# First layer's batch 0: norm, routing and slots moved into the attention's last group of heads

## The chip, the core and the metric

The kernel runs on one core of a Trainium2 chip. The core has engines that work beside each other, each with its own instruction stream in order: PE (TensorE, matrix products and transposes into banks of PSUM), DVE (VectorE), ACT (ScalarE), POOL (GpSimd) and SP (SyncE, which here issues DMAs). They wait for one another by semaphores. The metric is the device time of one execution in microseconds, less is better.

## What is computed

Two layers over x of 4 batches x 1024 tokens x 128 channels, all float32. Only layer 0 matters here:

```python
h = adaln(x)                       # layer norm, scale and shift per batch
qkv = h @ W_attn; q, k = rope(q), rope(k)          # 16 heads of 8
y = softmax(causal(q k^T / sqrt(8))) @ v
x = x + gate * (y @ W_proj + b_proj)
h = adaln(x)                       # second norm of the layer
scores = softmax(h @ gate_w.T)     # 8 experts, the best 2 of each token
out = sum over the 2 experts of  score * (silu(g) * u) @ down_e
out = out + sigmoid(h @ seg.T) * shared(h)   # a shared expert, 352 wide
x = x + gate * out
```

Layer 1 is an S4 layer and a second mixture of experts; its code isn't touched.

## The kernel before

**Attention** (attention_phase). The 4 x 16 heads are 16 groups of four, `NQUAD`; group t has 27 items (`NTI`) of transposed scores, which PE writes into two places, tpa (two units) and tpb (one unit). ACT takes exponentials from them into `prob` (line 912), POOL masks the diagonal blocks (line 744), PE multiplies with the values into `ops` (line 878), ACT copies the sums to `osb` (line 898). Beside them runs work that is written out by hand in `PERIOD` and `LATE`: after item m of group t PE does the entries of `behind(t, m)`. Those that need a bank take one of the two banks `sps` in turn: PE waits (`acquire`) until DVE has freed the bank of the item before last, and DVE takes the banks in the same order (`ready`, `freed`, semaphore `s_free`). Entries are: S, scores whose row maxima DVE takes (line 569), for the next groups, so group 15 has none; MAXT, the maxima turned (808, 941, 943) and sent by SP as rows into the operands of the next group (705), which the group's first scores wait for; O0 and O1, the two halves of outputs turned (814) and divided (947, 952); V, value products, which need no bank; TURN s, half batch s of y turned (823, copy 958); PROJ s, its output projection (830), gated and added to x by DVE (966, 969). There are eight TURN and eight PROJ, placed from group 14, item 19, on. `(NQUAD, m)` stands for places behind the last group, where its last value products and O items are. Project 0 and 1 complete x of batch 0.

**Layer 0's routing** (route_parts), the next block, after all engines have ended the attention (line 708). For each batch of 8 tiles: statistics on DVE (98 to 106), square root on ACT (1489), normed rows on DVE into `w.h[0]` (1336 to 1345), turned by PE (1605), copied by ACT to hT, which is the memory of `w.v` (1502), logits with the turned router matrix (1614, 1351), best two experts (1354 to 1361), counts (1367, 1368), ranks by two matmuls (1620, 1621), weights and slots (1379 to 1398), and POOL scatters the rows, one indirect DMA for each tile and expert, into `xg` (1247). Batch b starts from the carry of b-1. The order on PE: router, batch 0, shared weights turned (1080, 1083), ranks 0; then for each b: the weights of experts 2b and 2b+1 turned (1076, 1083), first chunk of the shared expert for b (1585), batch b+1, the other two chunks and their down products (1596), ranks b+1. DVE: statistics 0, rows 0, statistics 1, experts 0, places 0, rows 1; then products of the shared expert (1308) around batch b+1 and rows b+2. ACT: root 0, copies, shared weights copied, exponentials 0; then as PE. SP loads the router (1214, 1216), the shared weights (1065, 1066) and the experts' (1060 to 1066). Half of the shared expert (`EARLY`) is done here, the rest between the expert tiles, which follow on the same PE (1896, 1904, 1921) as soon as a first wave of tables (batches 0 to 2 scattered) is there; POOL scatters their results (1791).

## Time and profile before

| | |
|---|---|
| median of 3 runs | 1142.19 us (1139.87 to 1143.62) |
| span of the profiled execution | 1139.4 us |
| PE, DVE, ACT, POOL busy | 84%, 72%, 62%, 40% of the span |
| attention, last group (505.2 to 530.9) | PE 25.64 of 25.70 us |
| layer 0's routing (540.2 to 629.4) | 89.2 us |
| expert tiles of layer 0 from | 629.4 us |

The time of the profiled execution outside its span is not given; the span runs from its first to its last instruction. A line of the timeline reads: start, duration, engine, line of the kernel, operation, output<-inputs, shapes, count of instructions merged; in brackets the idle time of the engine before it and what ended it. A busy PE is not PE at its peak, since the ends of matmuls are modelled. PE's clock has two levels, 2.4 GHz (1.00 in the column) and 1.2 GHz (0.50).

### The profile page before, as it was taken

Reading aid. Unit: us, or ns where it says so; the run is one execution under the profiler, and the core shown is the slowest. Engines: PE = TensorE matmul, PEld = TensorE weight load, DVE = VectorE, ACT = ScalarE, POOL = GpSimd, SP = SyncE. Lnnn points to the kernel's source line nnn. Section 1 sums busy time; section 2 is a strip of 40 time slices with the busy share of each in tenths; the row PEclk is TensorE's granted clock in tenths of the full one; section 3 lists DMA queues with packets and bytes.
Section 4 is the critical chain, followed back from the end, with each engine's and each line's share of the span. In section 5 each row is a group of like instructions: output and inputs, shape, how many; then the busy total and the mean of one; then the engine's idle time right before and its main releaser. Section 6 shows DMA issues by size and latency. Waiting matters only on the chain. (4 is left out here: it accounts for less than half of the span.)

```text
span 1139.4 us, 26868 instructions
## 1 busy us (share of the span) xinstructions
PE 952.8 (84%) x9021; PEld 620.4 (54%) x9021; DVE 820.3 (72%) x2061; ACT 701.6 (62%) x1465; POOL 456.0 (40%) x526
## 2 busy tenths in 40 slices
PE   4675699999999999998678899984867769999993
PEld 2342243334333333344455688874655558999991
DVE  5888889999999999965866555556585874644434
ACT  3695277787888777775464566664602656666660
POOL 5807221223321122221277756561200176775441
PEclk9886599999999999999688999997968766999996
DMA  7235202111111100000321332639056233342216
GB/s 211 75 121 183 94 32 74 39 39 40 55 52 46 40 30 30 2 2 1 89 71 52 98 83 73 192 92 298 2 150 169 63 101 95 82 107 72 66 52 228
DMA packets 102430, 96.90 MB, mean 85 GB/s; under 512 B 15181, under 2 KB 85672, under 8 KB 102296
## 3 DMA queue, kind: packets, MB, share of 16 engines
q1 hardware_dynamic: 88120, 75.16, 22.9%
q0 software_dynamic: 8640, 17.84, 4.6%
q10 hardware_dynamic: 5536, 2.18, 0.7%
q8 instruction: 76, 1.25, 0.5%
q14 instruction: 58, 0.48, 0.1%
HBM read 60.05 MB, written 34.82 MB: 83 GB/s over the span
## 5 line engine op out<-in xcount | busy, mean ns | idle before, releaser
L569 DVE TENSOR_REDUCE part<-sps 128x2 f32<-128x1024 f32 (+2 forms) x307 | 327.5, 1114 | 25.6 <-PE sps L557 14.0
L912 ACT ACTIVATE prob<-tpa 128x1024 f32<-128x1024 f32 (+1 forms) x208 | 192.8, 927 | 45.4 <-PE tpa L858 43.6
L744 POOL TENSOR_SCALAR_AFFINE_SELECT prob<-prob 128x512 f32<-128x512 f32 x128 | 80.5, 641 | 306.2 <-ACT prob L912 306.2
L1791 POOL DMA_INDIRECT yk<-yo,place x142 | 144.7, 1019 | 104.1 <-ACT yo L1820 85.5
L1247 POOL DMA_INDIRECT xg<-pair,slot x128 | 127.2, 994 | 91.5 <-DVE slot L1398 53.5
L878 PE MATMUL ops<-prob,vs 128*32 128x512 f32 (+3 forms) x1536 | 157.9, 498 | 0.1
L912 ACT ACTIVATE prob<-tpb 128x512 f32<-128x512 f32 (+1 forms) x224 | 126.8, 566 | 35.2 <-PE tpb L858 35.1
L550 PE MATMUL sps<-qk 48*128 48x512 bf16 (+2 forms) x734 | 133.0, 339 | 12.3 <-DVE part L569 8.3
L1910 PE MATMUL banks<-xT,y 128*128 128x128 f32 x852 | 109.1, 279 | 1.6 <-ACT y L1805 0.7
L1848 DVE COPY place<-xt 128x1 uint32<-128x1 uint32 x142 | 21.7, 153 | 115.7 <-ACT esg L1814 77.9
L1910 PEld LDWEIGHTS banks<-xT,y 128*128 128x128 f32 x852 | 102.8, 195 | 2.8 <-issue 2.0
L858 PE MATMUL tpa<-qk 50*128 50x512 bf16 (+3 forms) x512 | 85.8, 325 | 5.2 <-ACT prob L912 5.1
L858 PE MATMUL tpb<-qk 50*128 50x512 bf16 (+3 forms) x256 | 82.7, 343 | 2.9 <-DMA qk<-mrow 2.2
L550 PEld LDWEIGHTS sps<-qk 48*128 48x128 bf16 x734 | 41.4, 94 | 73.3 <-DVE part L569 50.2
L557 PE MATMUL sps<-half 64*128 64x128 bf16 x976 | 66.8, 207 | 0.0
L1904 PE MATMUL banks<-xT,up_at 128*128 128x128 f32 (+1 forms) x426 | 60.1, 277 | 7.9 <-ACT xT L1800 5.6
L858 PEld LDWEIGHTS tpa<-qk 50*128 50x128 bf16 x512 | 28.2, 94 | 69.3 <-ACT prob L912 61.1
L557 PEld LDWEIGHTS sps<-half 64*128 64x128 bf16 x976 | 51.9, 98 | 20.8 <-issue 2.0
L1820 ACT ACTIVATE yo<-banks,xt 128x128 f32<-128x128 f32 x142 | 52.2, 368 | 17.7 <-PE banks L1921 16.1
L1921 PE MATMUL banks<-down,y 128*128 (+1 forms) x426 | 59.1, 275 | 0.2 <-issue 0.2
L1814 ACT ACTIVATE esg<-banks 128x384 f32<-128x384 f32 x71 | 34.9, 491 | 38.0 <-PE banks L1910 37.5
L1904 PEld LDWEIGHTS banks<-xT,up_at 128*128 128x128 f32 (+1 forms) x426 | 52.0, 187 | 11.2 <-ACT xT L1800 7.0
(365 smaller groups left out, 1870.9 us busy)
## 6 DMA issues: line engine op xcount, KB each, us to landing
xt<-xg SPq DMA_DIRECT2D x142, 65.0 KB
qk<-term SPq DMA_DIRECT2D x24, 256.0 KB, 2.7
qk<-qk SPq DMA_DIRECT2D x64, 96.0 KB
arena<-kpad SPq DMA_DIRECT2D x6, 1024.0 KB, 12.0
powers<-powr SPq DMA_DIRECT2D x8, 516.0 KB, 5.7
pair<-powers SPq DMA_DIRECT2D x8, 516.0 KB
qk<-qk SPq DMA_DIRECT2D x64, 64.0 KB
pair<-yk SPq DMA_DIRECT2D x8, 512.0 KB, 6.9
```

What stands on the lines that cost most here:

```text
L550: ins = nc.tensor.matmul(out[:, s, at * wd:(at + 1) * wd], qk[lo:lo + KR, 0, x, i * P:(i + 1) * P], qk[lo:lo + KR, 1, x, c0:c0 + wd], star ...
L557: ins = nc.tensor.matmul(out[:, s, (at + 1) * wd - P + 64 * u:(at + 1) * wd], w.half[lo:lo + 64, 0, u, :], w.half[lo:lo + 64, 1, u, 64 * u ...
L569: return nc.vector.tensor_reduce(to, src, AX.X, ALU.max, negate=True)
L744: nc.gpsimd.affine_select(out=blk, in_=blk, pattern=[[0, HQ], [1, P]], compare_op=ALU.is_ge, fill=0.0, base=0, channel_multiplier=-1).then ...
L858: ins = nc.tensor.matmul(slot_of(t, m)[:, bank, col:col + n], qk[t % 4][lo:lo + KR + 2, 1, x, j * P:(j + 1) * P], qk[t % 4][lo:lo + KR + 2 ...
L878: ins = nc.tensor.matmul(ops[32 * h:32 * h + 32, o0:o0 + n], vs[t % 2][:, j, h, :], prob[:, PBUF[c] * HQ + u, col:col + n], start=c in OPE ...
L912: nc.scalar.activation(prob[:, at:at + len(units), 0:n], slot_of(t, m)[:, :, 0:n], ACT.Exp, scale=float(HD) ** -0.5).then_inc(exp_done, 1)
L1247: nc.gpsimd.indirect_dma_start(out=d.xg[layer], out_offset=bass.IndirectOffsetOnAxis(ap=w.slot[:, k, t:t + 1], axis=0), in_=w.h[k][:, t, : ...
L1791: nc.gpsimd.indirect_dma_start(out=d.yk, out_offset=bass.IndirectOffsetOnAxis(ap=place[:, u:u + 1], axis=0), in_=yo[u][:], in_offset=None) ...
L1904: ins = nc.tensor.matmul(pg[n % 2][0:cw, m * P:(m + 1) * P], up_at[n % WST][:, m * P:m * P + cw], xT[n % 4][:], start=True, stop=True)
L1910: ins = nc.tensor.matmul(out[:, m * P:(m + 1) * P], up_at[n % WST][:, (k * M + m) * P:(k * M + m + 1) * P], xT[n % 4][:], start=True, stop ...
L1921: ins = nc.tensor.matmul(pd[n % 2], hid[n % WST][0:cw, m, :], wt[0:cw, m, :], start=m == 0, stop=m == M - 1)
```

## The change

Norm, logits, choice of experts, ranks and slots of batch 0 are new entries of `LATE`, with banks of the same ring where they need one: ROUTER (the router matrix turned), STAT u (statistics of batch 0, 1), NORM u (half of batch 0's normed rows), NORMED u (turned, copied to the start of `w.v`), LOGITS, RANKS, WEIGHTS. TURN and PROJ entries move up. ACT takes the square root behind item 2 of group 15 and the exponentials of the routing behind the group's last. SP loads the router matrix behind group 9. Temporaries lie in a quarter of `w.v`; `w.slot` and `w.shw` are allocated before the attention. Layer 0's block copies batch 0's normed rows to `w.h[0]` (ACT) and `w.h[1]` (DVE) and starts with batch 1's root; the counts of all its semaphores are lower by one batch (`early = 1`).

```diff
-    (NQUAD - 2, 19): [(TURN, 0, 0)], (NQUAD - 2, 25): [(TURN, 1, 0)], (NQUAD - 1, 1): [(PROJ, 0, 0)],
-    (NQUAD - 1, 3): [(TURN, 2, 0)], (NQUAD - 1, 7): [(PROJ, 1, 0)], (NQUAD - 1, 10): [(TURN, 3, 0)],
-    (NQUAD - 1, 12): [(PROJ, 2, 0)], (NQUAD - 1, 17): [(TURN, 4, 0)], (NQUAD - 1, 20): [(PROJ, 3, 0)],
-    (NQUAD - 1, 25): [(TURN, 5, 0)], (NQUAD, 0): [(PROJ, 4, 0)], (NQUAD, 3): [(TURN, 6, 0)],
-    (NQUAD, 14): [(PROJ, 5, 0)], (NQUAD, 24): [(TURN, 7, 0)], (NQUAD, 25): [(PROJ, 6, 0)],
-    (NQUAD, 26): [(PROJ, 7, 0)],
+    (NQUAD - 2, 19): [(TURN, 0, 0)], (NQUAD - 2, 20): [(TURN, 1, 0)], (NQUAD - 2, 22): [(PROJ, 0, 0)],
+    (NQUAD - 2, 24): [(PROJ, 1, 0), (STAT, 0, 0)], (NQUAD - 2, 26): [(ROUTER, 0, 0)],
+    (NQUAD - 1, 1): [(TURN, 2, 0)], (NQUAD - 1, 3): [(TURN, 3, 0)], (NQUAD - 1, 4): [(NORM, 0, 0)],
+    (NQUAD - 1, 5): [(PROJ, 2, 0)], (NQUAD - 1, 6): [(NORM, 1, 0)], (NQUAD - 1, 8): [(NORMED, 0, 0)],
+    (NQUAD - 1, 9): [(PROJ, 3, 0)], (NQUAD - 1, 10): [(NORMED, 1, 0)], (NQUAD - 1, 12): [(LOGITS, 0, 0)],
+    (NQUAD - 1, 15): [(STAT, 1, 0)], (NQUAD - 1, 17): [(TURN, 4, 0)], (NQUAD - 1, 19): [(TURN, 5, 0)],
+    (NQUAD - 1, 20): [(RANKS, 0, 0)], (NQUAD - 1, 22): [(PROJ, 4, 0)], (NQUAD - 1, 24): [(TURN, 6, 0)],
+    (NQUAD, 0): [(PROJ, 5, 0)], (NQUAD, 1): [(PROJ, 6, 0)], (NQUAD, 3): [(WEIGHTS, 0, 0)],
+    (NQUAD, 24): [(TURN, 7, 0)], (NQUAD, 26): [(PROJ, 7, 0)],
...
+def first_routing(nc, w, ctx):
...
+    def root(act):
+        act.wait_ge(var_done, 1)
+        nc.scalar.activation(w.t1[:, s], w.t1[:, s], ACT.Sqrt).then_inc(root_done, 1)
+
+    def rows(dve, u):
+        if u == 0:
+            dve.wait_ge(root_done, 1)
+            link(v.reciprocal(w.rstd[:, s], w.t1[:, s]))
+        for t in range(4 * u, 4 * u + 4):
+            ins = v.tensor_scalar(w.first_rows[:, t, :], w.x[:, t, :], w.mean[:, t:t + 1], w.rstd[:, t:t + 1],
+                                  ALU.subtract, ALU.mult)
+        link(ins)
...
+    def turn(pe, u, out):
+        pe.wait_ge(h_done, u + 1)
+        for j in range(4):
+            ins = nc.tensor.transpose(out[:, 0, j * C:(j + 1) * C], w.first_rows[:, 4 * u + j, :], w.ident[:])
+        return ins
+
+    def logits(pe, hT, out):
+        for j in range(TPB):
+            ins = nc.tensor.matmul(out[:, 0, j * NR:(j + 1) * NR], hT[:, j * C:(j + 1) * C], w.rt0[:], start=True, stop=True)
+        return ins
...
+                    if t == len(rows_of):
+                        sp.dma_start(router[0:NE, :], d.gate_w).then_inc(router_in, 16)
+                        sp.dma_start(router[NE:NE + 1, :], d.seg).then_inc(router_in, 16)
...
+                def logits_item():
+
+                    pe.wait_ge(s_free, max(EARLY_AT[ROUTER, 0], EARLY_AT[NORMED, 0], EARLY_AT[NORMED, 1]))
+                    out = acquire()
+                    filled(early.logits(pe, w.first_hT, out))
...
+                        if m == 2 and t == NQUAD - 1:
+                            early.root(act)
+                act.wait_ge(s_free, EARLY_AT[LOGITS, 0])
+                early.exponentials(act)
                 o_copy(NQUAD - 1, 1)
...
+                        elif kind == LOGITS:
+                            src = ready()[:, 0, 0:TPB * (NE + 1)]
+                            freed(nc.vector.tensor_copy(early.lg, src.rearrange("p (t r) -> p t r", r=NE + 1)))
+                            dve.wait_ge(s_free, used[0])
+                            early.experts_of(dve)
+                        elif kind == RANKS:
+                            early.places(dve, ready(), freed)
+                            dve.wait_ge(s_free, used[0])
+                            early.slots(dve)
+                        elif kind == WEIGHTS:
+                            early.weights(dve)
...
+            if b < early:
+                pool.wait_ge(first_kept, 2)
+            else:
+                pool.wait_ge(h_kept, b + 1 - early)
+                pool.wait_ge(slots_done, b + 1 - early)
...
+            v.tensor_copy(w.h[1][:, 0:TPB, 0:C], w.first_rows)
+            for k in range(2):
+                ins = v.tensor_copy(weight(k, 0), w.first_weights[:, k])
+            ins.then_inc(first_kept, 1)
+            v.tensor_copy(run[1][:, :, 0:1], w.first_carry.rearrange("p (e o) -> p e o", o=1))
...
-            rows(0)
-            statistics(1)
-            experts_of(0)
-            places(0)
             rows(1)
...
-        root(0)
-        batch(0)
-        if layer == 0:
-            copy_weights(act, NE)
-            exponentials(0)
+        nc.scalar.copy(w.h[0][:, 0:TPB, 0:C], w.first_rows).then_inc(first_kept, 1)
+        root(1)
+        copy_weights(act, NE)
...
         transpose_weights(pe, NE)
-        ranks(0)
```

## Rows read from the trace of the kernel before

**Rows 1.** Stage table: length, busy us (instructions) PE, PEld, DVE, ACT, POOL; clock, DMA, GB/s
```profile
505.20:530.90 25.70, 25.64 (x211) 11.99 (x211) 9.69 (x16) 19.64 (x29) 5.51 (x8) 1.00 0.00 1
...
559.30:568.50 9.20, 6.06 (x30) 4.03 (x29) 8.82 (x33) 5.12 (x9) 5.75 (x5) 0.87 0.32 90
...
540.50:541.00 0.50, 0.00 (x0) 0.00 (x0) 0.28 (x5) 0.50 (x1) 0.50 (x5) 0.53 0.00 0
...
561.00:561.50 0.50, 0.50 (x2) 0.19 (x1) 0.50 (x3) 0.50 (x1) 0.00 (x0) 0.98 0.64 168
```

**Rows 2.** Waits, 505.2 to 531: who waited for whom, us, times, longest us
```profile
ACT prob L912 <- PE tpa L858: 2.9, 8, 0.7
```

**Rows 3.** Timeline, seam of groups 14 and 15, and one turn and projection on PE
```profile
505.19 0.39 PE L858 MATMUL tpb<-qk 50*128 50x512 bf16 x1 [0.99 <-DMA qk<-mrow]
...
508.40 0.66 PE L823 MATMUL sps<-ident,y 128*128 128x128 f32 x4
...
511.53 1.16 PE L830 MATMUL sps<-wo,powr 128*128 128x128 f32 x8
```

**Rows 4.** Timeline, the attention's end and the next block's first instruction
```profile
530.88 1.06 PE L878 MATMUL ops<-prob,vs 128*32 128x512 f32 x8
...
533.64 0.29 DVE L952 TENSOR_TENSOR y<-sps,rec 128x128 f32<-128x128 f32 x1
...
538.78 0.69 DVE L969 TENSOR_TENSOR x<-x,powr 128x512 f32<-128x512 f32 x1
...
540.16 1.28 ACT L1489 ACT_TABLE_LOAD   x1 [7.56 <-PEq L708]
```

**Rows 5.** Timeline of ACT, table load and square root of batch 2
```profile
568.16 1.28 ACT L1489 ACT_TABLE_LOAD   x1
...
569.46 0.21 ACT L1489 ACTIVATE t<-t 128x8 f32<-128x8 f32 x1
```

**Rows 6.** Timeline of PE, with one row of ACT, layer 0's front
```profile
553.33 1.41 PE L1080 MATMUL banks<-ident,rows_w 88*128 88x88 f32 x8
...
559.30 2.82 PE L1585 MATMUL banks<-v,shgu 128*128 128x512 f32 x4
...
565.91 0.66 PE L1605 MATMUL banks<-ident,pair 128*128 128x128 f32 x4 [1.83 <-DVE pair L1345]
...
566.41 2.21 PE L1614 MATMUL banks<-rt,v 128*128 128x9 f32 x16
...
568.47 3.34 PE L1585 MATMUL banks<-v,shgu 128*128 128x512 f32 x4
...
571.85 0.60 ACT L1477 ACTIVATE sg<-banks 128x512 f32<-128x512 f32 x1 [0.88 <-PE banks L1585]
```

**Rows 7.** Timeline of DVE, batch 0 of layer 0
```profile
540.95 1.65 DVE L98 BATCH_NORM_STATS2 bnst<-x 128x6 f32<-128x128 f32 x8
...
543.36 0.17 DVE L106 SCALAR_TENSOR_TENSOR t<-t 128x8 f32<-128x8 f32 x1
...
544.04 1.11 DVE L1340 TENSOR_SCALAR pair<-x,mean,rstd 128x128 f32<-128x128 f32 x4
...
553.51 0.23 DVE L1351 COPY lg<-banks 128x72 f32<-128x72 f32 x1 [1.94 <-PE banks L1614]
...
556.68 0.31 DVE L1368 TENSOR_TENSOR_SCAN cum<-keep_sum,run 128x72 bf16<-128x72 bf16 x1
```

**Rows 8.** Timeline of SP's queue, POOL and PE; last the landing of the expert weights
```profile
541.62 0.48 SPq L1066 DMA_DIRECT2D dn_w<-in_sd  x1
...
561.52 1.20 POOL L1247 DMA_INDIRECT xg<-pair,slot  x1 [18.91 <-DVE slot L1398]
...
626.69 10.82 SPq L1776 DMA_DIRECT2D xt<-xg  x9
...
629.38 0.27 PE L1896 MATMUL banks<-ident,xt 128*128 128x128 f32 x1
...
DMA to landing us min/median/max: 1.8/2.2/3.3
```

More of the change, by code:

```diff
@@ L1 @@
+import math
 from contextlib import ExitStack
@@ L584 @@
 TURN, PROJ = "turn", "project"
+ROUTER, NORMED, LOGITS, RANKS = "router", "normed rows turned", "logits", "ranks"
+STAT, NORM, WEIGHTS = "statistics", "normed rows", "weights"
+NO_BANK = (V, STAT, NORM, WEIGHTS)
 LATE = {
-    (NQUAD - 2, 19): [(TURN, 0, 0)], (NQUAD - 2, 25): [(TURN, 1, 0)], (NQUAD - 1, 1): [(PROJ, 0, 0)],
-    (NQUAD - 1, 3): [(TURN, 2, 0)], (NQUAD - 1, 7): [(PROJ, 1, 0)], (NQUAD - 1, 10): [(TURN, 3, 0)],
-    (NQUAD - 1, 12): [(PROJ, 2, 0)], (NQUAD - 1, 17): [(TURN, 4, 0)], (NQUAD - 1, 20): [(PROJ, 3, 0)],
-    (NQUAD - 1, 25): [(TURN, 5, 0)], (NQUAD, 0): [(PROJ, 4, 0)], (NQUAD, 3): [(TURN, 6, 0)],
-    (NQUAD, 14): [(PROJ, 5, 0)], (NQUAD, 24): [(TURN, 7, 0)], (NQUAD, 25): [(PROJ, 6, 0)],
-    (NQUAD, 26): [(PROJ, 7, 0)],
+    (NQUAD - 2, 19): [(TURN, 0, 0)], (NQUAD - 2, 20): [(TURN, 1, 0)], (NQUAD - 2, 22): [(PROJ, 0, 0)],
[7 more added lines that the diff above has]
+    (NQUAD, 24): [(TURN, 7, 0)], (NQUAD, 26): [(PROJ, 7, 0)],
 }
@@ L674, in attention_phase @@
         qk_in = w.qk_in
+        early = first_routing(nc, w, ctx)
+        router, router_in = sb("router_first", [NE + 1, C]), sem("router_in")
         m_in = [sem(f"m_in{b}") for b in range(4)]
@@ L831, in project, with router_item @@
                     filled(ins)
+                def router_item():
+                    pe.wait_ge(router_in, 32)
+                    out = acquire()
+                    filled(nc.tensor.transpose(out[:, 0, 0:NE + 1], router[:], w.ident[0:NE + 1, 0:NE + 1]))
+                def logits_item():
+                    pe.wait_ge(s_free, max(EARLY_AT[ROUTER, 0], EARLY_AT[NORMED, 0], EARLY_AT[NORMED, 1]))
+                    out = acquire()
+                    filled(early.logits(pe, w.first_hT, out))
                 def ring(items):
@@ L844, in ring @@
                             project(t)
-                        else:
+                        elif kind == ROUTER:
+                            router_item()
+                        elif kind == NORMED:
+                            filled(early.turn(pe, t, acquire()))
+                        elif kind == LOGITS:
+                            logits_item()
+                        elif kind == RANKS:
+                            filled(early.ranks(pe, acquire()))
+                        elif kind in (O0, O1):
                             o_item(t, n)
@@ L1117, in route_parts @@
     NR = NE + 1 if layer == 0 else NE
+    early = 1 - layer
     cols = chunks_of(SI)
@@ L1213, in sync_part @@
             gate.load(sp, 0)
-        sp.dma_start(router[0:NE, :], (d.gate_w, d.wg)[layer]).then_inc(r_in, 16)
-        if layer == 0:
-            sp.dma_start(router[NE:NE + 1, :], d.seg).then_inc(r_in, 16)
+        if layer == 1:
+            sp.dma_start(router[0:NE, :], d.wg).then_inc(r_in, 16)
         if layer == 0:
@@ L1398, in places @@
             v.tensor_copy(w.slot[:, :, s], slf[:]).then_inc(slots_done, 1)
-            dve.wait_ge(slots_done, b + 1)
-        v.memset(run[0][:, :, 0:1], 0.0)
+            dve.wait_ge(slots_done, b + 1 - early)
+        if layer == 0:
+            v.tensor_copy(w.h[1][:, 0:TPB, 0:C], w.first_rows)
+            for k in range(2):
+                ins = v.tensor_copy(weight(k, 0), w.first_weights[:, k])
+            ins.then_inc(first_kept, 1)
+            v.tensor_copy(run[1][:, :, 0:1], w.first_carry.rearrange("p (e o) -> p e o", o=1))
+        else:
+            v.memset(run[0][:, :, 0:1], 0.0)
         v.tensor_scalar(first_row[:], w.iota[:, 0:NE], float(RTILES * P), None, ALU.mult)
@@ L1624, in ranks @@
             ins.then_inc(rank_in, 1)
-        pe.wait_ge(r_in, 16 * (2 - layer))
-        nc.tensor.transpose(router_ps, router[0:NR, :], w.ident[0:NR, 0:NR]).then_inc(r_tr, 1)
-        pe.wait_ge(rt_done, 1)
+        if layer == 1:
+            pe.wait_ge(r_in, 16)
+            nc.tensor.transpose(router_ps, router[0:NR, :], w.ident[0:NR, 0:NR]).then_inc(r_tr, 1)
+            pe.wait_ge(rt_done, 1)
         def batch(b):
@@ L1639, in tensor_part @@
                 gate.project(pe, s)
-        batch(0)
-        if layer == 1:
+            batch(0)
             gate.gates(pe, 5)
@@ L2853, in program @@
                 w.down = so("down", [P, NE, (2, 3)[layer], C])
-                w.rt = so("rt", [P, (NE + 1, NE)[layer]])
+                w.rt = w.rt0 if layer == 0 else so("rt", [P, NE])
                 if layer == 0:
```

160 lines of the change are left out of this document (127 added, 33 removed).

## The prediction

> **What bounds the kernel now.** I read the stage table first, then the waits and the timeline around the seam between the attention and the first expert layer, since the change touches nothing else. B is the start of layer 0's block: 540.16 in the trace, 0.69 us after the last projection's sum ends at 539.47 [rows 4].
>
> In the last group of heads (t = 15) PE is busy 25.64 of 25.70 us, ACT 19.64, DVE 9.69 [rows 1]. ACT has 6.1 us free and waits 2.9 of them for the two-unit scores alone [rows 2]. So this group goes by PE, and what is put in on PE is paid in full, while DVE has 16 us free. Ahead of it PE stood 0.99 us for the row maxima's DMA [rows 3].
>
> Layer 0's front is a chain with a cold PE: shared weights turned from 553.33, the first shared product 559.30, then batch 1's transposes wait for DVE (1.83 us before the one at 565.91), logits, and shared chunk 1 at 568.47 [rows 6]. In 559.30 to 568.50 DVE is busy 8.82 of 9.20 us, PE 6.06 [rows 1]. DVE works through batch 0 first and reaches batch 1's rows only after batch 0's slots, whose first scatter starts at 561.52 [rows 8]. From there the batches follow one another in the same order of work, and the expert tiles follow on PE at 629.38; the first tile's load is issued at 626.69 [rows 8]. A shift of chunk 1 therefore reaches the end whole, if nothing else is late.
>
> **What the change costs: the attention.** PE's items, start to start: a turn 0.6 (0.66 less the overlap), a projection 1.1 (1.16 less it) [rows 3]; logits of two halves 2.21 us for 16 matmuls, so 1.1 for 8 [rows 6]; ranks two bf16 matmuls, 0.4 (bound: 0 to 1.1, fewer columns than the logits' eight); router, one small transpose, 0.2.
>
> Ahead of the last group's last value product (530.88, [rows 4]) PE did turns 0 to 5 and projections 0 to 4. It will do turns 0 to 6, projections 0 to 6, the router, two turns of normed rows, logits and ranks: 0.6 + 2 x 1.1 + 0.2 + 1.2 + 1.1 + 0.4 = 5.7 us more.
>
> Off that comes the 0.99 us that PE stood for the maxima. This cover is used up exactly: turn 1 now stands ahead of the maxima on PE and DVE, so the maxima are freed some 1.0 us later (0.6 on PE, or 0.7 of copy on DVE, bounds 0.3 to 1.4), and the group's first scores at 505.19 could start at 506.2 at best; PE's own work (two projections and the router, 2.4 us) ends there at about 506.6. Leaves **+4.7**.
>
> ACT gets a square root in the middle of exponentials: two table loads and the root, 1.28 + 0.21 + 1.28 = 2.8 us [rows 5]. Queued behind it on ACT is the exponential of item 3; behind that PE, whose scores 5 need that bank. PE has scores 4 and one O turn to do meanwhile, and by my schedule stands from 510.9 to 513.4. ACT has slack to catch up, PE hasn't: **+2.5** (bounds 1.0, if PE's other items fill the hole, to 2.8). Statistics must be ready by then: DVE has projections 0 and 1 (two passes of 0.69 each, [rows 4]) and statistics, 540.95 to 543.53 = 2.6 [rows 7], ends about 509.6, against 511.1 when the root's table is in. Margin 1.5.
>
> Rows show a load from 568.16 to 569.44 and the root at 569.46, so nothing stands between [rows 5]. The Trainium skill (ScalarE: Activation LUTs, What ACT_TABLE_LOAD costs) says otherwise: a drain of 1.38 us with every switch of set, about 2.66 in all. By it the two switches would cost 2.8 us more; the trace's rows don't agree, so it is only a rival.
>
> The two-bank ring makes PE wait for DVE at two places. (a) Logits need both normed halves copied out. By my schedule DVE does norm 0 from 511.7 (0.2, row passes 1.1 [rows 7], two of 0.69: 2.8), projection 2, norm 1 (2.5), copy, projection 3, copy: done 522.7; PE arrives at 521.9: 0.8. (b) Ranks need turn 4's bank, and DVE has ahead of that the experts' picking (553.51 to 556.99 = 3.5, [rows 7]), the O item (its product 0.29 [rows 4], 0.55 with the reciprocal), statistics 1 (2.6) and the copy 0.7: free at 531.35, PE there at 531.0: 0.35. Together **+1.2**, bounds 0 and 6.5 (rival 3). DVE's load in the group grows from 9.7 to some 23 us in 33, so it isn't the bound, only late at times.
>
> The tail gets shorter: after the last O item (533.64, [rows 4]) only turn 7 and projection 7 are left: turn 0.66, copy 0.69, projection 1.13, two DVE passes 1.4, with hand-overs 4.1, against 539.47 - 533.93 = 5.5 now. **-1.4**. The weights' five small DVE operations lie beside the last value product; two exponentials (0.46) lie in ACT's wait for it. The normed rows of batch 0 have no part in that chain.
>
> Sum of the attention: 4.7 + 2.5 + 1.2 - 1.4 = **+7.0**, bounds +4 to +13.
>
> SP's two router loads move to group 10, on a queue with nothing due; free. GpSimd's copy of v for group 15 is long done where DVE now waits for it; free. Eight more semaphores to clear at the block's end: 0 to 0.2.
>
> **What it gives: layer 0.** SP begins with the shared weights at once, 0.64 us earlier. Before, the last of them was issued by 542.10; a load of this kind lands after 1.8 to 3.3 us [rows 8]. I take B+3.5 (bounds 2.9 to 4.7). From there to the first shared product (turning, ACT's copies, experts 0 and 1) it was 559.30 - 553.33 = 5.97 us [rows 6], and nothing in it goes but the ranks' 0.1: B+9.4 against B+19.1: **-9.7**. DVE's copies (about 2, then the root's table at B+2.6) and rows of batch 1 (0.2 + 2 x 2.5) end near B+7.9, so they are no longer waited for. That takes out the waits ahead of the transposes: product 2.8, two transposes with a copy between, logits 2.2: chunk 1 at B+16.3 against B+28.3, **-12.0**. There ACT is late next: statistics 2 on DVE behind the first product, root 2 with its loads, and chunk 1's silu at B+19.0 instead of B+31.7 [rows 6]: -12.7. If the clock stays low, transposes take 1.1 and logits 3.4, and it is -10. I take **-12.0**.
>
> The clock: granted 0.53 in the half microsecond from 540.5, after PE's last matmul, back at 0.98 at 561.0, 1.7 us into the big shared products [rows 1]. The new gap on PE (6 us of tail and loading) also loses it, and the same sequence of work precedes its return, so I give it back at the same point of the work.
>
> GpSimd's 64 scatters of 1.27 us begin at 561.52 [rows 8] and run nearly without a break. Batch 0's can now start near B+2.6, batch 1's waits for its slots near B+26.5: the queue ends 15 us earlier, so it stays under PE's 12. Its first scatters share the DMA with the weights of experts 0 and 1; a microsecond more there costs little (estimate 0.3), as PE doesn't ask for them before B+7. From the first expert tile on the code is the same.
>
> Net +7.0 - 12.0 = **-5.0 us**. The profiled execution has a span of 1139.4 us (its own total isn't given), 2.8 us under the median of 1142.19, so I take the difference off the median: 1137.2.
>
> **The rivals.**
> 1. *Ring well filled:* the hole of the table loads is filled by other PE items and no bank is waited for. Attention +4.7 + 1.0 - 1.4 = +4.3, layer 0 -12.7: -8.4, **1133.8**. For: ACT has 5.6 us of slack in the group; against: PE executes in order and scores 5 stand ahead of what could fill. 0.17.
> 2. *Layer 0 stays cold or waits for weights:* weights land at B+4.7, or the clock comes back only after the logits. -9.5 instead of -12: net -2.5, **1139.7**. For: the low clock lasted from 540.5 to 561 through PE's work in between [rows 1]; against: the same matmuls brought it back. 0.15. With it the table rival, as a mechanism of this group: ACT stands 1.4 us more at either load and PE with it, attention +9.8, net -2.2, **1140.0**; the rows at 569.46 speak against. The skill's section named above gives that price. 0.05.
> 3. *The ring serialises (slower):* the point is the bank that ranks need. If PE reaches turn 5 and ranks right behind the logits, it stands there for DVE's whole 3.5 + 0.55 + 2.6 + 0.7 = 7.35 us less one item, some 6, and the late copy hits the next exponentials; if statistics 0 also miss the root by 2 to 3 us, attention is +4.7 + 5 + 8 - 1.4 = +16, net about +5 with -11: **1147**. It is slower from the point where all stalls in the group exceed 12 us. For: several waits of PE on DVE that were not there; against: 25 us of scores and value products lie between the items. 0.13.
> 4. *Doesn't do what it says:* layer 0's front would not move if it hung on transfers, not on DVE. PE turns the shared weights 11 us after their issue [rows 6, 8], so it didn't hang on them before; the rest of the doubt is rival 2's.
>
> **How the numbers follow.** Forecast 0.50, around 1137.2 with its own range 1133.5 to 1141. What a measurement of this kernel can tell from no change is 0.3%, 3.4 us, so the line is at 1138.8: of the forecast's half 0.37 lies below it, 0.13 above. Faster 0.37 + 0.17 = 0.54; same 0.13 + 0.20 = 0.33; slower 0.13. The range runs from 1132 (a little under rival 1) to 1143.5, which leaves out rival 3 and little else.
>
> **What would show it.** Right: last value product of group 15 some 8 us later; two table loads there with PE idle 2 to 3 us before scores 5; PE idle times ended by DVE's copies of normed rows and of turn 4; group 15 with DVE above 20 us; last sum near 546.5; from B, first shared product at 9.4, chunk 1 at 16.3, first expert tile at 77 instead of 89.2. Wrong: a last sum before 544 or after 550; a first product later than B+11; a tile start at B+80 or more; any change behind the expert layer beyond a microsecond, which I count as nothing.

## The result, and the profile after

The changed kernel took 1140.34 us (median of 20 runs), the kernel before 1143.76 beside it: ratio 0.9968, 95% interval 0.9954 to 0.9982, so 3.7 us faster by the ratio (2.1 to 5.3). A second set of 12 runs on another chip gave 0.9996 (0.9970 to 1.0021); a gain of 2.1 to 3.4 us is what both intervals allow, and the second set by itself shows none. The profiled execution has a span of 1136.9 us against 1139.4. I had forecast 1137.2 for the median.

The total hides errors of opposite sign, so I go stretch by stretch. The profile after already ran 1.87 us late before anything of the change acts. I therefore measure the attention from one value product of group 14 that comes ahead of all moved items, to group 15's last value product, and call this stretch **D**; its first row stands below for both kernels, its last for before is in [rows 4]. First the kernel before, then after, timelines of PE with two rows of ACT at the root (start, length, engine, line, operation, out<-in, and the idle time ahead with who ended it):

```profile
496.75 1.07 PE L878 MATMUL ops<-prob,vs 128*32 128x512 f32 x8
```

```profile
498.62 1.07 PE L1037 MATMUL ops<-prob,vs 128*32 128x512 f32 x8
...
508.61 0.37 PE L1017 MATMUL tpb<-qk 50*128 50x512 bf16 x1 [0.54 <-ACT prob L1071]
...
511.79 1.28 ACT L699 ACT_TABLE_LOAD   x1
513.08 0.21 ACT L699 ACTIVATE t<-t 128x8 f32<-128x8 f32 x1
513.31 1.28 ACT L1071 ACT_TABLE_LOAD   x1
...
515.47 0.50 PE L1017 MATMUL tpa<-qk 50*128 50x384 bf16 x3 [2.64 <-ACT prob L1071]
515.90 1.93 PE L1037 MATMUL ops<-prob,vs 128*32 128x512 f32 x8
517.76 2.08 PE L970 MATMUL sps<-wo,powr 128*128 128x128 f32 x8
...
528.24 1.95 PE L721 MATMUL sps<-rt,v 128*128 128x9 f32 x16
530.12 0.39 PE L1017 MATMUL tpa<-qk 50*128 50x512 bf16 x2
...
545.72 1.06 PE L1037 MATMUL ops<-prob,vs 128*32 128x512 f32 x8
```

After's D runs from 498.62 to 545.72 = 47.10 us, before's from 496.75 to 530.88 = 34.13: **+12.97**, where my sum had 4.7 + 2.5 + 1.2 = 8.4. The two table loads and the 2.64 us of PE's stand are there as forecast. What isn't in my sum is in the lines behind them: a value product of 1.93 us where it takes 1.06, a projection of 2.08 where [rows 3] has 1.16. The granted clock, in windows of half a microsecond (length, busy us of PE, PEld, DVE, ACT and POOL, then the clock):

```profile
514.00:514.50 0.50, 0.00 (x0) 0.00 (x0) 0.50 (x3) 0.50 (x1) 0.00 (x0) 1.00 0.00 0
515.50:516.00 0.50, 0.50 (x7) 0.20 (x11) 0.49 (x1) 0.29 (x1) 0.00 (x0) 0.50 0.00 0
...
524.00:524.50 0.50, 0.50 (x5) 0.09 (x1) 0.50 (x2) 0.10 (x1) 0.00 (x0) 0.50 0.00 0
526.50:527.00 0.50, 0.50 (x6) 0.24 (x4) 0.47 (x2) 0.43 (x1) 0.00 (x0) 1.00 0.00 0
```

PE is busy in the whole of the last three, yet from 515.0 to 525.5, for 10.5 us, it gets 1.2 GHz instead of 2.4. In group 15 of before the clock is 1.00 throughout [rows 1]. PE's waits in that part of after (who waited for whom: us in total, times, longest):

```profile
PE tpa L1017 <- ACT prob L1071: 2.6, 1, 2.6
PE tpb L1017 <- ACT prob L1071: 0.8, 2, 0.5
PE ops L1037 <- POOL prob L881: 0.3, 1, 0.3
```

D as one window (length, then PE's busy time), before, after, and in `places_apart_root_on_dve` of run 5, which has the same items of the routing on PE and a clock of 1.00 from end to end:

```profile
496.75:530.88 34.13, 32.96 (x275) 14.61 (x273) 13.53 (x23) 26.02 (x39) 8.01 (x12) 1.00 0.01 1
498.62:545.72 47.10, 43.30 (x323) 21.54 (x321) 32.62 (x114) 29.34 (x44) 7.87 (x12) 0.89 0.01 2
497.35:540.80 43.45, 39.21 (x322) 19.81 (x320) 34.53 (x124) 26.24 (x41) 8.32 (x12) 1.00 0.01 2
```

The moved and added work on PE is thus 39.21 - 32.96 = 6.25 us at full clock, where I had counted 5.7. PE stands 3.80 us (47.10 - 43.30) instead of 1.17, which is 2.63 more. The rest of D's +12.97, 43.30 - 39.21 = **4.1 us, is the clock**.

Behind D, from the last value product to the last sum, it is 7.55 us (553.27 - 545.72) instead of 8.59: -1.0. PE waits 1.00 us there for DVE's O product, since DVE's `WEIGHTS` stand ahead of it. Then layer 0, whose block starts at B = 554.02:

```profile
554.02 0.33 SPq L1252 DMA_DIRECT2D rows_w<-in_sg  x1
...
558.89 1.44 PE L1267 MATMUL banks<-ident,rows_w 88*128 88x88 f32 x8 [7.15 <-DMA dn_w<-in_sd]
...
564.53 2.83 PE L1776 MATMUL banks<-v,shgu 128*128 128x512 f32 x4
...
570.83 1.96 PE L1776 MATMUL banks<-v,shgu 128*128 128x512 f32 x4
...
573.64 0.60 ACT L1670 ACTIVATE sg<-banks 128x512 f32<-128x512 f32 x1
```

The first shared product is at B+10.5 (I said 9.4), chunk 1 at B+16.8 (16.3), its silu at B+19.6 (19.0). Batch 1's, 2's and 3's first products start at B+27.6, 46.2 and 64.9; before they stood at B+39.7, 60.1 and 80.5. The first expert tile starts at 627.64 = B+73.6 instead of B+89.2 [rows 8]. The last two batches, window by window, first after, then before:

```profile
581.62:600.26 18.64, 15.00 (x74) 10.34 (x74) 15.16 (x76) 12.19 (x23) 14.11 (x15) 0.87 0.26 79
600.26:618.92 18.66, 14.73 (x75) 9.34 (x74) 15.65 (x74) 9.45 (x21) 14.39 (x15) 0.91 0.15 51
```

```profile
579.83:600.22 20.39, 15.98 (x73) 11.13 (x73) 14.87 (x75) 12.09 (x24) 15.52 (x17) 0.83 0.27 79
600.22:620.66 20.44, 15.98 (x73) 11.09 (x73) 16.09 (x75) 9.31 (x21) 15.64 (x16) 0.83 0.16 50
```

The same work takes 1.8 us less per batch: PE's busy time falls by 1.0 and 1.25 us, at a mean clock of 0.87 and 0.91 instead of 0.83, and the rest are shorter stands. In sum: late start 1.87, attention 12.97 - 1.04 = 11.93, layer 0 15.6 back: the first tile starts 1.74 us earlier (627.64 against 629.38), and behind it 0.8 us more are gained.

### The profile page after: what moved, and what is told of

The parts are those of the page before. It is cut to its first block and busy times, and to the rows that moved or that the text cites. A ratio compares the mean times of both kernels' runs of the same rounds, so it can differ in the third digit from the quotient of the medians.

```text
span 1136.9 us, 26887 instructions
## 1 busy us (share of the span) xinstructions
PE 951.1 (84%) x9021; PEld 614.8 (54%) x9021; DVE 822.9 (72%) x2070; ACT 701.1 (62%) x1464; POOL 454.6 (40%) x526
## 3 DMA queue, kind: packets, MB, share of 16 engines
q8 instruction: 76, 1.25, 0.5%
## 5 line engine op out<-in xcount | busy, mean ns | idle before, releaser
L1037 PE MATMUL ops<-prob,vs 128*32 128x512 f32 (+3 forms) x1536 | 160.2, 505 | 0.3 <-POOL prob L881 0.3
L2010 ACT ACTIVATE yo<-banks,xt 128x128 f32<-128x128 f32 x142 | 52.1, 367 | 17.5 <-PE banks L2111 15.6
L2004 ACT ACTIVATE esg<-banks 128x384 f32<-128x384 f32 x71 | 34.8, 490 | 39.7 <-PE banks L2100 39.3
## 6 DMA issues: line engine op xcount, KB each, us to landing
arena<-kpad SPq DMA_DIRECT2D x6, 1024.0 KB, 12.1
```

Of the source, the lines that this page charges most:

```text
L1037: ins = nc.tensor.matmul(ops[32 * h:32 * h + 32, o0:o0 + n], vs[t % 2][:, j, h, :], prob[:, PBUF[c] * HQ + u, col:col + n], start=c in OPE ...
```

## The experiments

Each ratio is to the kernel before, timed on the same chip in the same set of runs. Low stretch means a run of half-microsecond windows whose granted clock is below 0.75; it is 0.50 in all but the first or last of them. The table is worked out from the timelines (D, start of the first and last product) and from half-microsecond windows between D's ends; kernels of one set were timed together.

The theory behind the first set: the clock term comes from the 2.64 us that PE stands behind the table loads. Its rivals: the loads cost their length alone (A), or PE has more work than I counted (B). When the first set spoke against the tables as the only cause, theory 2 took their place: any stand of PE of about 1 us or more brings a low stretch, whoever causes it. Theory 3 puts the logits' narrow products in the stand's place.

```
kernel                     set  ratio (95% interval)       D, us  low stretches inside D, us
before                     all  1                          34.13  none
changed                    1    0.9968 (0.9954 to 0.9982)  47.10  515.0-525.5
root_left_out              2    0.9969 (0.9938 to 1.0000)  49.73  521.5-538.5
filler_at_root             2    0.9963 (0.9942 to 0.9984)  47.08  527.0-533.5
positions_alone            2    1.0026 (1.0005 to 1.0047)  38.14  none
head_filled (as changed)   2    0.9982 (0.9961 to 1.0002)  50.05  516.0-519.5, 529.5-540.0
changed_again              3    0.9996 (0.9970 to 1.0021)  47.06  517.5-521, 531-534.5
places_apart               3    0.9996 (0.9978 to 1.0014)  48.64  516.5-526.5
places_apart_root_on_dve   3    0.9929 (0.9905 to 0.9953)  43.45  none
positions_and_logits       3    1.0043 (1.0025 to 1.0061)  40.96  523.0-526.5
places_apart_filler        4    0.9948 (0.9929 to 0.9968)  44.67  none
root_on_dve                4    0.9973 (0.9948 to 0.9999)  47.54  521.5-528, 531.5-535
best_again                 4    0.9962 (0.9940 to 0.9985)  46.47  528.0-535.0
logits_split               5    0.9976 (0.9954 to 0.9999)  44.99  none
```

**1. The positions alone.** The kernel before, with turns and projections where the change puts them:

```diff
-    (NQUAD - 2, 19): [(TURN, 0, 0)], (NQUAD - 2, 25): [(TURN, 1, 0)], (NQUAD - 1, 1): [(PROJ, 0, 0)],
+    (NQUAD - 2, 19): [(TURN, 0, 0)], (NQUAD - 2, 20): [(TURN, 1, 0)], (NQUAD - 2, 22): [(PROJ, 0, 0)],
+    (NQUAD - 2, 24): [(PROJ, 1, 0)], (NQUAD - 1, 1): [(TURN, 2, 0)], (NQUAD - 1, 3): [(TURN, 3, 0)],
...
```

> The kernel before, with the turns and projections at the places that they have after the change, and nothing of the routing moved. My terms: 0.6 + 2 x 1.1 = 2.8 us more on PE ahead of the last value product, less the 0.99 that PE stood for the maxima, so +1.8 there; the tail 1.4 shorter; layer 0 as before. Last value product 532.7, last sum 539.9, time 1143.8 + 0.4 = 1144.2. If the clock stays at full in group 15, the whole missing clock term belongs to the root; if this kernel too shows a low clock there, or a last sum beyond 542, the moved projections have a part in it.

Measured 1147.6 us, 1.0026: 3.0 us slower than before (0.6 to 5.4), where I expected 0.4. The clock stays at 1.00, D grows by 4.01 instead of 1.8. PE's waits from 497 to 535:

```profile
PE tpb L861 <- ACT prob L915: 1.1, 2, 0.7
PE tpa L861 <- ACT prob L915: 0.6, 2, 0.3
PE ops L881 <- POOL prob L747: 0.3, 1, 0.3
PE ops L881 <- ACT osb L901: 0.2, 1, 0.2
```

2.2 us of stands, and 2.8 + 2.2 - 0.99 = 4.0, which is D's growth. Turns and projections packed together keep PE from ACT's next scores; ACT then runs dry, and PE pays at the scores behind them. The 0.99 us for the maxima is gone as forecast, and something else stands in its place.

**2. The root taken away.** The copy in its place loads no table:

```diff
-        nc.scalar.activation(w.t1[:, s], w.t1[:, s], ACT.Sqrt).then_inc(root_done, 1)
+        nc.scalar.copy(w.t1[:, s], w.t1[:, s]).then_inc(root_done, 1)
```

> The changed kernel, with ACT's square root of batch 0's variances replaced by a copy (the root itself is left out, so the routing of batch 0 is another; the number of expert tiles is fixed). No table is loaded in group 15. Theory (the stand of PE behind the table loads also took its clock, and that is the term that I missed): the 2.64 us stand before scores 5 goes, the clock stays at 0.98 where it was 0.50 (515.0 to 525.1), which gives back another 4.5 us of PE time; PE then reaches the logits at about 521 and waits 1 to 2 us for DVE's normed halves, since DVE's work is no shorter. Last sum 5 us earlier, time 1140.3 - 5.2 = 1135.1. Rival A (the loads cost their 2.6 us and nothing else, the low clock there has another cause): the value product after scores 5 still takes 1.9 us, time 1137.7. Rival B (PE's stand is hidden, the missing microseconds are PE work that I counted too low): within 1 us of 1140.3.

Measured 1143.3 us, 0.9969 (0.9938 to 1.0000): no better than the changed kernel, and its 12 runs lie far apart (1134.5 to 1149.3). That misses 1135.1. PE's timeline has why:

```profile
519.93 0.65 PE L716 MATMUL sps<-ident,v 128*128 128x128 f32 x4 [1.58 <-DVE v L1156]
...
522.20 3.58 PE L721 MATMUL sps<-rt,v 128*128 128x9 f32 x16
...
526.25 1.94 PE L1037 MATMUL ops<-prob,vs 128*32 128x512 f32 x8
```

The profiled execution is the slowest of the twelve, so its low stretch may be longer than most. The 2.64 us are gone, PE comes to the normed rows earlier and stands 1.58 us for DVE, and from 521.5 the clock is low for 17 us, under a PE that is nearly always busy. So table loads aren't needed for a low stretch; it also follows a stand that DVE causes.

**3. PE kept busy through the loads, first try.**

```diff
-    (NQUAD - 1, 1): [(TURN, 2, 0)], (NQUAD - 1, 3): [(TURN, 3, 0)], (NQUAD - 1, 4): [(NORM, 0, 0)],
+    (NQUAD - 1, 1): [(TURN, 2, 0)], (NQUAD - 1, 3): [(TURN, 3, 0)], (NQUAD - 1, 4): [(NORM, 0, 0), (WARM, 0, 0)],
...
+                    for j in range(15):
+                        ins = nc.tensor.transpose(out[:, 0, j % 4 * P:(j % 4 + 1) * P], w.ident[:], w.ident[:])
```

> The changed kernel, with root and table loads left where they are, and one item more in the ring of banks, in the place where PE stands: 15 transposes of the identity (2.5 us at full clock) between the O turn and scores 5, freed by a one-column copy on DVE behind the normed rows. Theory (the stand costs its clock): PE works through the loads, scores 5 start at 515.4 as before, and the granted clock stays at 0.98 behind them, so the value product takes 1.06 instead of 1.93 and the projection 1.16 instead of 2.08; 4.5 us are gained, of which 1 to 1.5 are lost again as PE waits for DVE's normed halves at the logits: 1140.3 - 3.2 = 1137.1, faster although it does more. Rival (the low clock has another cause): clock 0.50 from 515 on as before, 1140.3, or up to 2.5 us more if the filler delays scores 5.

Measured 1140.37 us, 0.9963, not the 1137.1 hoped for: no difference from the changed kernel that can be told. The value product behind scores 5 did take 1.06 us, so the low stretch behind the root is gone. But the 15 transposes took only 1.86 us, PE stood 0.85 behind them and 0.97 (to 522.07) for DVE at the normed rows, and a low stretch came at 527 instead, 5 us behind the last of these stands and 1 us behind the logits. Inconclusive by itself; it led to run 6.

**4. The same question at the seam with layer 0.** 18 transposes of the identity at the head of layer 0's PE program:

```diff
+        for j in range(18 * (1 - layer)):
+            nc.tensor.transpose(pT[:, j % 4 * C:(j % 4 + 1) * C], w.ident[:], w.ident[:])
         if layer == 1:
             pe.wait_ge(r_in, 16)
```

> The changed kernel, with 18 transposes of the identity at the head of layer 0's PE program, where PE waits for the shared weights (554.0 to 558.9), into a bank that its first transposes overwrite. Theory (the low clock of layer 0's front is the price of PE's gap at the seam): the clock is at 0.98 when the weights come, turning them takes 1.5 instead of 2.3 us, the first shared product 1.96 instead of 2.83; first shared product at B+9.6 instead of B+10.5, chunk 1 at B+15 instead of B+16.8; the time falls by 1.5 to 2.5 us, to 1138.3. Rival (a low stretch comes anyway, later): the clock falls again inside batch 1 and the first tile stays at B+73.6, time 1140.3.

```profile
558.03 4.10 PE L1818 MATMUL banks<-ident 128*128 128x128 f32 x18 [2.70 <-PEq L845]
...
562.50:571.00 8.50, 6.99 (x25) 4.78 (x26) 3.08 (x7) 4.08 (x11) 6.70 (x6) 0.52 0.66 172
```

Here the forecast fell: 1143.15 us, 0.9982, and the clock is 0.52 until 571, 13 us after the filler began. With B = 557.60 the first product is at B+10.6, nothing won. Filling the gap once the clock had fallen didn't bring it back sooner in this run. All code up to layer 0 is that of the changed kernel; its D of 50.05 against 47.10 is the spread from run to run, and goes with 14 us of low clock instead of 10.5.

**5. Places apart, root on ACT or on DVE, and the changed kernel again** (one set). The places:

```diff
+    (NQUAD - 1, 12): [(NORMED, 0, 0)], (NQUAD - 1, 14): [(NORMED, 1, 0)], (NQUAD - 1, 17): [(LOGITS, 0, 0)],
+    (NQUAD - 1, 19): [(TURN, 4, 0)], (NQUAD - 1, 20): [(TURN, 5, 0)], (NQUAD - 1, 22): [(PROJ, 4, 0)],
+    (NQUAD - 1, 23): [(STAT, 1, 0)], (NQUAD - 1, 24): [(RANKS, 0, 0)], (NQUAD - 1, 26): [(TURN, 6, 0)],
```

The root on DVE, in `rows` in place of the reciprocal, with `root` no longer called on ACT:

```diff
+            link(v.tensor_scalar(y.bitcast(U32), var.bitcast(U32), -0.5, 1597463007.0, ALU.mult, ALU.add))
+            for _ in range(3):
+                link(v.tensor_tensor(t, y, y, ALU.mult))
+                link(v.scalar_tensor_tensor(out=t, in0=t, scalar=-0.5, in1=var, op0=ALU.mult, op1=ALU.mult))
+                link(v.scalar_tensor_tensor(out=y, in0=t, scalar=1.5, in1=y, op0=ALU.add, op1=ALU.mult))
```

> The changed kernel with only the places of seven ring items moved: both turns of normed rows, the logits, turns 4 to 6, the ranks and statistics 1 come later in group 15, so that DVE has its work done before PE asks; the root stays on ACT with its two table loads. Theory 2 (each stand of PE of about 1 us or more in group 15 is followed by a stretch at 0.50, whoever causes it; with the root left out the 1.58 us behind DVE's copy did it instead of the 2.64 behind the tables): the tables' stand is still there, so a low stretch follows it, and the time is that of the changed kernel, ratio to before 0.996 to 0.998. Theory 3 (the clock falls behind the logits, eight products of nine columns, not behind stands): the low stretch moves with the logits to 4 us later, same time.

> The places of the run before, and the root taken on DVE: a first guess from the bits of the number and three Newton steps, ten DVE instructions of 128x8, about 2 us in all, instead of the square root on ACT. No table load in group 15 and no wait of PE for DVE there. Theory 2: no stand of PE above 0.7 us, no low stretch in group 15, PE's part ends 2.6 + 5 us earlier than in the changed kernel; net of the other stands (2.2 us behind ACT, as in the run with the positions alone) last value product some 9 us behind that of before instead of 13, time 1144.9 - 10 = 1135, ratio 0.991. Theory 3: PE's stands are gone but a low stretch of 10 us or more follows the logits; 2.6 us gained at most, ratio 0.995.

> The changed kernel as it is, once more, on the chip of these runs, so that the others are compared with it here, and for a second profile of it. If the low stretch of group 15 belongs to the table loads it starts again within a microsecond of the 2.64 us stand. Ratio to before 0.9968 as measured; the place where layer 0 loses clock may differ from run to run.

Measured: `places_apart` 1143.13 us, 0.9996; `places_apart_root_on_dve` **1135.52 us, 0.9929 (0.9905 to 0.9953)**; `changed_again` 1143.33 us, 0.9996. With the same places the root's home is worth 1143.13 - 1135.52 = 7.6 us in this set (by the ratio of `best_again` in the next, 0.9962, only 3.9). In D it is 48.64 - 43.45 = 5.2 us: PE's busy time falls by 4.2, from 43.37 to 39.21, which is the clock, and its stands by 1.0 only, from 5.27 to 4.24, since small waits take the place of the 2.64. `places_apart`, at the root:

```profile
515.27 0.34 PE L1017 MATMUL tpa<-qk 50*128 50x384 bf16 x3 [2.64 <-ACT prob L1071]
515.54 1.27 PE L1037 MATMUL ops<-prob,vs 128*32 128x512 f32 x8
516.74 2.08 PE L970 MATMUL sps<-wo,powr 128*128 128x128 f32 x8
```

and group 15 of `places_apart_root_on_dve` as one window, its clock 1.00 from end to end, with DVE at 29.5 of 36 us:

```profile
505.00:541.00 36.00, 31.76 (x265) 16.13 (x268) 29.54 (x116) 21.37 (x33) 6.84 (x11) 1.00 0.00 1
```

**6. PE kept busy through the loads, at the new places.** `places_apart`, root on ACT with both table loads, and 21 transposes that nobody needs.

> The run with the places apart and the root on ACT with its tables (1143.1), and 21 transposes of the identity on PE where it stands behind the tables: 2.6 us of work that nobody needs. Theory 2: no stand, so no low stretch in group 15; the 2.6 us themselves are not won back, the clock's 5 are: 1138.1, ratio 0.994. Rival T: clock falls all the same, ratio 0.9996 or more.

```profile
512.75 2.51 PE L988 MATMUL sps<-ident 128*128 128x128 f32 x21
515.47 0.34 PE L1026 MATMUL tpa<-qk 50*128 50x384 bf16 x3 [0.20 <-ACT prob L1080]
515.74 1.06 PE L1046 MATMUL ops<-prob,vs 128*32 128x512 f32 x8
516.73 1.16 PE L972 MATMUL sps<-wo,powr 128*128 128x128 f32 x8
```

Measured 1136.25 us, **0.9948** (0.9929 to 0.9968), expected 0.994. Scores 5 start as late as ever, at 515.47, but the product behind takes 1.06 us, the projection 1.16, and no low stretch follows. The kernel with 2.5 us of useless work more is 5.5 us faster than `places_apart` (0.9996 - 0.9948 = 0.0048, plus or minus 0.0027 when the two intervals are put together; the two were timed in different sets, each against the kernel before). From set to set the ratio of one and the same kernel moved by 0.0028 (changed) and 0.0033 (`places_apart_root_on_dve` and `best_again`), so by the times alone this is weaker than its interval says. D agrees with it: 44.67 us against 48.64. It is the clearest of the runs: the loads are there, the stand is not, and no low stretch follows. So the loads cost their length, the stand behind them costs the clock on top, and work in the stand saves that. Rival A, that the loads cost their length alone, falls with it.

**7. The other cell: root on DVE at the change's own places.**

> The changed kernel with its own places and the root on DVE in ten small instructions (2 us) instead of on ACT. No tables, but DVE ends its normed halves 2 us later than in the run with the root left out, which had PE stand 0.23 and 1.58 us for them. Theory 2: PE stands for both normed halves, about 2 us each, a low stretch follows, and nearly nothing is won against the changed kernel: ratio to before 0.997 to 0.999. Rival T (tables are the cause): 2.6 + 5 us less the 4 us of the new stands, ratio 0.994.

```profile
521.55 1.08 PE L721 MATMUL sps<-ident,v 128*128 128x128 f32 x4 [2.69 <-DVE v L716]
```

1140.09 us, 0.9973 (0.9948 to 0.9999), as theory 2 had it: DVE's 2 us now stand in PE's way (2.69 us), a low stretch starts at 521.5, and nothing is won. Rival T's 0.994 lies outside the interval, by little. The time alone doesn't decide it: `best_again`, in the same set and without such a stand, has 0.9962 (0.9940 to 0.9985), which can't be told from 0.9973. It is the profile, with no table load and a low stretch at the stand's end, that speaks for the stand.

**8. Are narrow products a stand too?** In eleven profiles, the two below among them, PE does the logits' eight products of nine columns in one piece. In ten they ran at full clock (1.95 us), and in six of these a low stretch began 0 to 1 us behind their end. One kernel has such products alone, put into `positions_alone`:

```diff
+                                ins = nc.tensor.matmul(out[:, 0, j * 9:(j + 1) * 9], w.ident[:], w.ident[:, 0:9], start=True, stop=True)
```

> The kernel before with the new positions of turns and projections, as in the run with the positions alone (which had no low clock in group 15 and took 1147.6), and one item more at the place of the logits: eight products of the identity by nine of its columns, freed by a one-column copy. No norm, no statistics, no root. Theory 2 (stands): 1.1 us more on PE, clock 0.98 throughout group 15, 1148.7. Theory 3 (logits): a stretch at 0.50 starts within 2 us behind the item, 5 us more besides, 1153.

```profile
520.52 1.95 PE L852 MATMUL sps<-ident 128*128 128x9 f32 x16
...
522.73 1.63 PE L887 MATMUL ops<-prob,vs 128*32 128x512 f32 x8
```

1149.93 us, 1.0043: 0.0017 over `positions_alone`, 2 us, with intervals that overlap. It lies between the two forecasts. Both took 1.1 us for products that take 1.9; with 1.9, theory 2's would have been 1149.5, close to what came. The profiled execution is the slowest of the seven (1153.5 us). A low stretch of 3.5 us does start at 523.0, half a microsecond behind the products, with no stand above 0.7 us ahead of it. The other two are the best kernel once more, and the same with its logits in two halves:

```diff
-    (NQUAD - 1, 17): [(LOGITS, 0, 0)],
+    (NQUAD - 1, 17): [(LOGITS, 0, 0)], (NQUAD - 1, 18): [(LOGITS, 1, 0)],
```

> The kernel with the places apart and the root on DVE once more, beside the three others on one chip. Theory 2: ratio 0.993 again, no low stretch between the group's first scores and its last value product, stands of PE in group 15 at most 0.7 us each. If a low stretch appears there all the same in this profile, stands are not needed for it and theory 2 holds on average only.

> The kernel with the places apart and the root on DVE (ratios 0.9929 and 0.9962 in two sets), with the eight narrow products of the logits in two ring items of four, one ahead of and one behind scores 18 and the value product that follows. In the ten profiles so far in which such a run of narrow products (1.95 us) was at full clock, a low stretch began within 2 us of its end in six, after small stands or none. Theory 2+3 (narrow products count as a stand: PE is busy, yet the clock goes): halves of 1.0 us with wide products between do not bring it down, no low stretch in group 15, ratio 0.992. Theory 2 alone (only stands count, the six are chance): the split changes nothing: ratio 0.9945, the mean of the two sets, and a low stretch as often as before.

`best_again` took 1138.22 us, 0.9962 (0.9940 to 0.9985), weaker than the 0.9929 of the first set, and its profile has the low stretch that I had named as the case against stands as the only cause:

```profile
525.08 1.95 PE L726 MATMUL sps<-rt,v 128*128 128x9 f32 x16
...
527.28 1.31 PE L1042 MATMUL ops<-prob,vs 128*32 128x512 f32 x8
...
528.96 1.11 PE L968 MATMUL sps<-ident,y 128*128 128x128 f32 x4
```

`logits_split` took 1140.79 us, 0.9976 (0.9954 to 0.9999): the forecasts of 0.992 and of 0.9945 are both missed. Its profile has no low stretch in D, but a new stand of 1.38 us, at a projection that waits for DVE's copy of a turn:

```profile
533.73 1.13 PE L975 MATMUL sps<-wo,powr 128*128 128x128 f32 x8 [1.38 <-DVE powr L1124]
```

What narrow products do to the clock stays **open**: the profiles point at them, the times don't confirm it.

**What is left of theory 2.** Its limit of about 1 us doesn't hold. The stand of 1.38 us here and the one of 0.99 us in the kernel before have no low stretch behind them in D; those of 0.9 to 1.0 us in `changed_again`, `head_filled` and `filler_at_root` have one, but only 4 to 5 us later and within 1 us of the logits' end. And `best_again` and `positions_and_logits` have low stretches without any stand above 0.7 us. What the profiles of D bear out is a narrower statement: each of the six stands of 1.58 to 2.69 us was followed by a low stretch within 1.6 us of its end. Layer 0 (560 to 628 us in the fourteen profiles) shows a tendency and no fixed limit: of 37 stands of PE of 1.6 to 1.9 us that began at full clock, 32 have a low stretch within 3 us of their end and four (1.61 to 1.77 us) have none within 6; of 23 stands of 1.37 to 1.54 us, 7 have one within 1 us and 16 none within 6. A stand made on ACT without a table load was to be `stand_without_tables` (eight copies on ACT in the root's place, forecast 0.9990 to 1.0005 by theory 2, 0.9954 by rival T); that kernel ran out of SBUF and has no time. Runs 2 and 7 have such stands behind DVE.

## Why the prediction came out as it did

The forecast of -5.0 and the measured -3.4 (difference of the two medians) agree within its own range, and the sign was right. The terms behind it were right in the chain that they follow, and wrong in sizes that nearly cancel: the attention cost 11.9 us instead of 7.0, layer 0 gave 15.6 instead of 12.0. That the difference came out within 2 us of the forecast is luck, and with the second set at 0.9996 the size of the gain itself is not sure.

- **Work on PE ahead of the last value product, +5.7.** 6.25, too small by 0.55. The turns and projections are right (`positions_alone` has 2.8 of the 5.7, and 35.73 - 32.96 = 2.8 measured). The logits are not: I had read the row of 16 at 566.41 [rows 6] as sixteen products and taken half. A float32 product has two records in these rows, as the projection's four products, x8, show [rows 3], so the 2.21 us were the price of eight already. At full clock they take 1.9 from their start to the next (528.24 to 530.12), not 1.1; the ranks take about 0.2, not 0.4. Rival B of the first set, more work than I counted, was true to this extent.
- **The 0.99 us of the maxima's wait goes, +4.7 left.** It went, and the group's first scores came 1.55 us later than before once the late start is taken off (508.61 - 505.19 - 1.87), where I had said 1.0 "at best" and 1.4 by PE's own work. But other stands took its place, 1.1 us in the changed kernel and 2.2 with the positions alone, all of them PE waiting for ACT or GpSimd. I had written that ACT has slack [rows 2]; slack over the group doesn't help where PE's own items sit between ACT and its next scores.
- **Table loads, +2.5.** 2.64, right, with the root 0.01 us behind its load (511.79 + 1.28 to 513.08). The Trainium skill (ScalarE: Activation LUTs, What ACT_TABLE_LOAD costs) has a drain of 1.38 us with every switch; the rows don't show it here either, and the table rival's 1.4 us more per load didn't come.
- **Ring waits on DVE, +1.2.** None in this profile, 0.96 us in `changed_again`; I take it that a PE slowed by the clock asks later, when DVE has caught up, which no run took apart. All stands of PE in D come to 3.8 us against 3.7 in my sum; that the sum agrees is chance, since apart from the 2.64 the stands are others than those that I named.
- **The clock in group 15, 0 in my sum: this is the step that failed.** I had looked for the clock only at the seam to layer 0, and took PE in group 15 for busy enough. It cost 4.1 us in the profiled run; the three profiles of this code have 7 to 14 us at 1.2 GHz in D. Run 6 prices it by time: 5.5 us (2.4 to 8.6), across two sets. At the seam my forecast held: the clock came back 1.7 us into the first shared product, as before (0.74 in the window from 566.0).
- **Tail -1.4.** -1.04; 0.33 us of the gap is DVE's `WEIGHTS` ahead of the O product (PE waits 1.00 there, 0.67 in `positions_alone`). I had put them "beside the last value product"; DVE came to them later than that.
- **Layer 0, -12.0.** Up to batch 1's first product it is 27.6 against 39.7, -12.1: right. By the first tile it is -15.6. In the eleven profiles with the routing moved, the first tile is at B+73.3 to B+75.8, once at B+79.4; in the three without, at B+88.5 to B+91.8. So -15 or so is no accident of one profile. The size that was off is the batch's length, 18.65 instead of 20.4 us, where the windows show the clock higher. I had claimed that a shift at chunk 1 "reaches the end whole"; it reached it enlarged. Why the clock is higher in the later batches when batch 0 is out of the way, no run took apart: **open**.
- **Weights ready B+3.5.** B+4.87, past my upper bound of 4.7; the first product came 1.1 us later for it (B+10.5), and chunk 1 only 0.5 later, since ahead of it PE waits for ACT's copy (0.82 us before the transposes at 568.61), not for weights.
- **Rivals.** Without the clock's 4.1 us the changed kernel would be at 1136.2, between the forecast and the ring well filled (1133.8); that is argued, not run. The slower rival needed stands of 12 us in the group; 3.8 of stands and 4.1 of clock is what came. Had layer 0 given only its 12.0, the kernel would have been level with before: 11.9 - 12.0.

## What to carry to other kernels

Where TensorE bounds a stage, a stand of 1.6 to 2.7 us in it cost more than its length in all six profiles that have one in group 15, since a stretch at half clock followed (in layer 0 it followed most of them, not all): place what makes TensorE wait (a table load, a copy) so that other items lie in front of TensorE's next dependence, and, if none is left, try useless transposes that fill the whole gap (21 of them paid in run 6; 15, which left 0.85 us open, didn't in run 3). Price a moved step by its work, by the stands, and by the clock, each by itself; check how many records one product has before you take a price from a row's count; and look for a stand not only behind the moved step but at each item whose feeder runs dry because your items sit together. `places_apart_root_on_dve` is faster than the kernel before in two sets (0.9929 and 0.9962), and than the changed kernel in the one set that has both (0.9996); `places_apart_filler` is faster than before in its one set (0.9948).

## What the runs showed of the hardware

- **In group 15 the clock fell soon after each stand of 1.58 us or more, and came back late.** In the four profiles with the stand of 2.64 us behind the tables (the changed kernel's three and `places_apart`), the low stretch starts between 0.5 us ahead of the stand's end and 1.2 us behind it; with 1.58 and 2.69 us behind DVE it came 1.6 and 0 us behind the end. It came back after 3.5 to 17 us, though PE was busy nearly all of that time. The Trainium skill (TensorE: Matmul & The Clock Gate, Part 1: The HAM clock gate) says that the low clock is the default and that activity releases it, and that the monitor runs free of the kernel, so that the point varies from run to run. The profiles of the same code agree on the second: 515.0 to 525.5 once, 517.5 to 521 and 531 to 534.5 in another. With the first they sit less well, since PE was busy through nearly all of the 10.5 us at 1.2 GHz.
- **The spread of the times goes with it.** The 12 runs of `changed_again` go from a span of 1136.4 us at a mean clock of 0.904 to 1151.8 at 0.890. A few microseconds of a kernel of this kind can't be read from one profile.
- **Filling a gap helped while the clock was still high, and not after, in one run each.** 2.51 us of transposes in group 15's gap kept it (run 6); 4.10 us of them in layer 0's gap, at 0.50 from their start, didn't bring it back for 13 us (run 4).
- **Ten dependent DVE instructions of 128x8** take 2.4 us, start to start 0.20 each but for one (512.08 to 514.49 in `places_apart_root_on_dve`), less than the two table loads and the root on ACT (2.8 us).
